# First attention: the order of a step's maxima and P times V on TensorE

### What is the reference?

```python
q = einsum('bqd,hd->bqh', rmsnorm(layernorm(x)) , wq)   # 32 heads x 16
k = einsum('bkd,hd->bkh', ctx, wk)                      # 8 heads x 16, repeated 4 times
v = einsum('bkd,hd->bkh', ctx, wv)
scores = einsum('bhqd,bhkd->bhqk', q, k) / sqrt(16)
attn = softmax(scores, axis=-1)
x = x + einsum('bqh,dh->bqd', einsum('bhqk,bhkd->bhqd', attn, v), wo)
# then: routed low-rank ffn, second attention (16 heads, 4 kv heads, dim 96), int8 ffn
```

### What was edited?

In a step of the first attention TensorE issues P times V of the step before it ahead of the step's maxima, and no longer behind them. The orders on ScalarE and VectorE, the ring of banks, the semaphores and all shapes stay.

```diff
                 if e + 1 < NE:
                     score(e + 1)
+                if e >= LAG:
+                    p_v(e - LAG)
                 for turn in plan[e]:
                     if turn[0] == "M":
                         take_turn(turn)
-                if e >= LAG:
-                    p_v(e - LAG)
                 for turn in plan[e]:
                     if turn[0] == "S":
                         take_turn(turn)
```

### What does the profiler show before the change?

How to read it: one execution, slowest core, us unless ns; L and a number is a source line. 1 busy time by engine, 2 the same in 40 slices (tenths; PEclk the granted TensorE clock), 3 DMA queues, 4 the chain that set the end, 5 groups by cost and what they waited for, 6 DMA issues and landing times. The chain is left out here.

```text
span 458.0 us, 7378 instructions; the slowest of 8 cores (447.5 to 458.0 us)
## 1 busy us (share of the span) xinstructions
PE 387.4 (85%) x2958; PEld 182.5 (40%) x2958; DVE 323.2 (71%) x473; ACT 259.6 (57%) x382; POOL 171.4 (37%) x154
## 2 busy tenths in 40 slices
PE   0679579999999999999996968979899989987764
PEld 0346332232333333333353436734445545542323
DVE  5957648988898788860155864978869898993354
ACT  3433226877777676777643414355687875972232
POOL 9138071211301232211303960025565765787020
PEclk9989889999999999999997999998999998998878
DMA  8977710000000000000049113001213121544000
GB/s 164 294 261 106 151 50 1 3 1 1 2 1 0 1 2 1 1 2 1 0 85 337 42 50 137 2 0 29 79 55 126 67 93 53 196 133 176 1 0 24
DMA packets 13958, 31.27 MB, mean 68 GB/s; under 512 B 1539, under 2 KB 3869, under 8 KB 13917
## 3 DMA queue, kind: packets, MB, share of 16 engines
q1 hardware_dynamic: 13923, 30.79, 23.4%
HBM read 29.17 MB, written 1.62 MB: 67 GB/s over the span
## 5 line engine op out<-in xcount | busy, mean ns | idle before, releaser
L474 DVE TENSOR_REDUCE a_mpart<-a_ps 128x2 f32<-128x1024 f32 x96 | 113.6, 1221 | 16.5 <-PE a_ps L592 15.2
L392 ACT ACTIVATE a_p<-a_ps 128x1024 f32<-128x1024 f32 (+1 forms) x104 | 104.7, 1022 | 35.6 <-PE a_ps L619 33.9
L1288 POOL TENSOR_TENSOR a_p<-a_p 128x512 f16<-128x512 f32 (+1 forms) x60 | 78.2, 1317 | 70.7 <-ACT a_p L1372 70.3
L633 PE MATMUL a_ps<-a_p,a_v 128*32 128x256 f32 (+1 forms) x832 | 66.2, 391 | 0.2 <-ACT a_p L392 0.2
L1595 PE MATMUL a_ps<-a_p,a_v 128*97 128x512 f16 (+1 forms) x180 | 51.1, 393 | 3.0 <-POOL a_p L1288 3.0
L1581 PE MATMUL a_ps<-a_q,a_k 98*128 98x512 f16 (+1 forms) x180 | 50.1, 388 | 0.8 <-ACT a_q L1352 0.8
L1426 DVE TENSOR_REDUCE a_mpart<-a_ps 128x1 f32<-128x512 f32 (+1 forms) x64 | 39.3, 637 | 15.7 <-PE a_ps L1552 15.0
L1371 ACT ACTIVATE a_p<-a_ps 128x512 f32<-128x512 f32 (+1 forms) x60 | 36.4, 607 | 20.7 <-PE a_ps L1595 19.4
L302 POOL TENSOR_SCALAR a_last_in<-a_pair_in 32x401 f32<-32x401 f32 (+1 forms) x12 | 6.3, 524 | 97.4 <-ACT a_pair_in L373 97.4
L619 PE MATMUL a_ps<-a_q,a_k 64*128 64x512 f16 (+1 forms) x208 | 40.7, 388 | 1.3 <-DVE a_mpart L474 1.0
L592 PE MATMUL a_ps<-a_k,a_q 64*128 64x512 f16 (+1 forms) x224 | 33.8, 334 | 5.9 <-ACT a_p L392 3.3
(11 more groups left out here) (239 smaller groups left out, 577.8 us busy)
## 6 DMA issues: line engine op xcount, KB each, us to landing
a_k<-in_ctxT SPq DMA_DIRECT2D x4, 800.5 KB, 14.6
f_wq_in<-in_wq SPq DMA_DIRECT2D x4, 768.0 KB, 12.8
a_stage<-in_wo SPq DMA_DIRECT2D x4, 768.0 KB, 6.0
f_raw<-in_Wd SPq DMA_DIRECT2D x4, 688.0 KB, 5.2
f_raw<-in_Wg SPq DMA_DIRECT2D x5, 512.0 KB, 3.5
f_raw<-in_Wu SPq DMA_DIRECT2D x5, 512.0 KB, 4.3
a_k<-a_k_parts SPq DMA_DIRECT2D x6, 200.1 KB, 7.4
a_v<-in_wq SPq DMA_DIRECT2D x1, 1024.0 KB, 21.2
```

The costliest lines, as they stand in the source:

```text
L392: act.activation(p_buf[0:n, e % NP, :, :], psum[0:n, bank:bank + 2, :], ACT.Exp, scale=float(HD) ** -0.5).then_inc(s_exp, 1)
L474: ins = dve.tensor_reduce(parts[:, :, m], psum[:, bank:bank + 2, 0:ln], AX, ALU.max)
L633: ins = pe.matmul(oT[row:row + VW, :], v_all[0:n, t, s * NG + g, :], p_buf[0:n, e % NP, s, r * QL:(r + 1) * QL], start=t == 0, stop=t == T ...
L1288: pool.tensor_tensor(p16[0:n, buf, 1, :], p32[0:n, buf, :], p16[0:n, buf, 0, :], ALU.subtract).then_inc(s_plo, 1)
```

### What were the times without the change?

| what | value |
|---|---|
| time, median of 3 runs | 461.09 us (459.56 to 476.43) |
| the profiled execution | 459.83 us |
| its span on the slowest core | 458.0 us (cores 447.5 to 458.0) |
| TensorE busy | 387.4 us, 85% |
| VectorE busy | 323.2 us, 71% |
| ScalarE busy | 259.6 us, 57% |
| GpSimd busy | 171.4 us, 37% |
| TensorE in 120 to 150 us of the span | 28.77 of 30 us |
| VectorE there | 25.84 us |
| ScalarE there | 22.85 us |

### Faster or slower?

The kernel now needs 2.0% more time.

| | before | with the change |
|---|---|---|
| time, median | 460.59 us | 469.43 us |
| ratio to before | | 1.0199 (95%: 1.0169 to 1.0229) |
| span of the profiled execution | 458.0 us | 467.4 us |
| TensorE busy | 387.4 us | 386.2 us |
| VectorE busy | 323.2 us | 323.7 us |

What follows compares the result with a forecast made beforehand. The prediction took TensorE as the first attention's engine without slack, held in turn by ScalarE and VectorE. Its terms, -9 us of ScalarE wait and +12 us of VectorE loop, gave +3 us: 464 us, range 456 to 473.

Steps and rivals of the forecast that it cites:

- the wait for ScalarE: First attention, ahead of the maxima: P times V fills TensorE's idle time; some 9 of 12.5 us come back.
- a loop that passes through VectorE: First attention's bank ring, over two steps: with P times V inside, 2.69 us instead of 2.04, or 1.35 a step.
- no work is added or removed: TensorE in the first attention: the new order changes no amount of work; no term was given for it.
- 60 plain steps: First-attention steps with maxima but no spare matmuls to hide the loop: 0.24 us each, 14 us at most.
- 2 for slack: Deduction from the loop's 14 us: an estimated 2 us is slack after spare steps and waiting paid already.
- Clock and transfers: Whole kernel: clock and transfers, like the later stages, were to stay as they are.

### Why the change cost 9 us where 3 were forecast

**The cause.** VectorE, above all where it makes the shift of a phase, that is, turns a phase's finished maxima into the two extra rows of the queries. With P times V ahead of the maxima, TensorE hands VectorE the maxima 0.65 us later after the scores in a step that had no wait (0.88 against 0.23 us), and 0.1 to 0.4 us later in one that had waited for ScalarE, while the scores of three steps on still wait for that reduction. With full reductions the loop of the first attention takes 168.2 us in the new order against 158.8 us in the old; with reductions of half the columns (0.69 instead of 1.22 us each) it takes 157.4 against 158.0 us. So 10.0 us of difference between the orders (9.4 + 0.6) hang on the length of VectorE's reductions, and the rest of the change is 0.6 us in its favour.

**The loss by terms.** The distance from the start of one group of TensorE's matmuls to the start of the next has a shortest value for each pair of kinds, among them 0.23 us from scores to maxima or back, 0.31 from either of them to P times V, 0.57 from P times V to any other but the matmuls of the shift (0.46). What a distance has beyond that is a wait. Summed over core 3 from the second scores of the loop to the last, in us:

| | before | with the change | difference | forecast |
|---|---|---|---|---|
| shortest distances of the order | 143.4 | 147.1 | +3.7 | 0 |
| wait ahead of the maxima (ScalarE) | 9.9 | 0.6 | -9.3 | -9 |
| wait ahead of the scores (VectorE) | 1.2 | 15.4 | +14.2 | +12 |
| wait ahead of P times V | 0.6 | 1.2 | +0.6 | 0 |

The differences add up to 9.2 us beside 9.4 in the loop. The names in brackets are the releasers that the trace gives. The steps of a phase are numbered 0 to 12 below; the shift's small matmuls run in step 9, and step 11 ends with the next phase's first scores.

**Right: what the change couples.** The forecast said that the wait for ScalarE is filled, worth 9 us, and that in exchange P times V enters a loop that passes through VectorE: scores, P times V, maxima, reduction, scores of two steps on, 2.69 us for two steps, 1.35 a step. Where nothing but reductions is in play the trace with the change shows that pace. The starts of three successive scores, 132.61, 133.96 and 135.25, are 1.35 and 1.29 us apart:

```profile
132.61 0.39 PE L619 MATMUL a_ps<-a_q,a_k 64*128 64x512 f16 x2
...
133.96 0.39 PE L619 MATMUL a_ps<-a_q,a_k 64*128 64x512 f16 x2
...
135.25 0.38 PE L619 MATMUL a_ps<-a_q,a_k 64*128 64x512 f16 x2
```

The Trainium skill, in "PSUM — Partial Sum Buffer", section "Engine vs sequencer instructions", says that the queues of ScalarE and VectorE are strict FIFO and that matmuls start and complete in program order. The trace agrees: in the old order P times V, whose exponentials were long done, stayed behind maxima that waited up to 0.4 us for ScalarE with TensorE idle, and with the change VectorE's copy of the shift at 130.60 us stays behind the reduction it had taken at 129.34.

**Right in size, but not kept whole: the gain.** The forecast took 9 us back, out of 12.5 us of idle time that the weight loads of the maxima showed with ScalarE as releaser. By the distances 9.3 us of that wait went. Idle time ahead of a weight load is a poor source for it all the same: loads run ahead and then stand. With the change the same row still has 32.1 us idle, 8.7 of them put down to ScalarE, where the matmuls behind show none. And a wait that goes shortens the loop only where no other ends beside it. In step 11 the old order waited 0.54 us for ScalarE, six times, while VectorE made the copy of the shift; with the change the same scores stand behind that copy. With half reductions, where the wait for VectorE is else nearly gone, that step was no shorter in the new order (1.68 against 1.67 us). The plain steps and those with the turn of an output were some 4.4 us shorter together, and that is what was kept of the 9 us, before the cost of the next paragraph in the steps with spare work or the shift. That VectorE's copy would take the place of ScalarE's wait was not in the forecast.

**Wrong: a cost put at nothing.** The forecast said that no work is added or removed, and gave TensorE's own sequence no term. But the old order kept scores and maxima side by side, two pairs of matmuls on half the rows each; there the maxima start 0.23 us after the scores, while P times V starts 0.31 us after either of them and the next matmuls 0.57 us after P times V. In a plain step the new order keeps such a neighbourhood, since the maxima stand next to the following scores. In a step with spare work, a shift or an output something comes between, and it is lost. By the shortest distances that is 22 x 0.09 us with spare work, 6 x 0.20 us with the shift (1.53 against 1.33) and 6 x 0.09 us with an output: 3.7 us. With the half reductions the first two kinds of step were 0.10 and 0.26 us longer. The Trainium skill, in "TensorEngine Tiling (Array Packing)", section "Key Properties", says that changing the tiling mode drains TensorE and that different tiles can work in parallel. The trace agrees in direction, by the 0.09 and 0.20 us; no run here shows which of the two properties they come from.

**Wrong: where the loop costs, and by 2 us how much.** The forecast spread 14 us at most evenly over 60 plain steps (52 were plain: 22 of the 86 with maxima had spare work, 6 the shift, 6 an output), less 2 for slack, and so charged 12; the wait ahead of the scores grew by 14.2 us. Near as the two are, that is in part luck, for only some 4 us of it are the forecast's loop in plain steps. The other 10.0 us lie in two steps of each of six phases, at the shift: 3.6 us in step 9 and 6.4 us in step 11. (3.3 of these 6.4 take the place of the wait for ScalarE told above.)

What there is of the plain loop shows best two steps behind the turn of an output (step 4), 2.7 us in six phases:

```profile
137.72 0.39 PE L592 MATMUL a_ps<-a_k,a_q 64*128 64x512 f16 x2
...
137.96 0.35 DVE L496 TENSOR_TENSOR a_attn<-a_ps,a_rec 128x64 f32<-128x64 f32 x2
138.23 2.35 DVE L474 TENSOR_REDUCE a_mpart<-a_ps 128x2 f32<-128x1024 f32 x2
...
139.51 0.39 PE L619 MATMUL a_ps<-a_q,a_k 64*128 64x512 f16 x2 [0.29 <-DVE a_mpart L474]
...
140.40 0.39 PE L592 MATMUL a_ps<-a_k,a_q 64*128 64x512 f16 x2
...
140.83 1.23 DVE L474 TENSOR_REDUCE a_mpart<-a_ps 128x2 f32<-128x1024 f32 x1 [0.25 <-PE a_ps L592]
```

The reduction began 0.51 us after its maxima (138.23 - 137.72, core 3), behind the norm of the output (line 496). Where VectorE is free it begins 0.43 us after them (140.83 - 140.40), so the norm accounts for 0.08 us, an estimate, of the 0.45 us that this step loses against its shortest length; the rest is the loop. Steps 3 and 4 of a phase took 1.12 + 1.57 = 2.69 us, which is the length that the forecast gave the loop for two steps. With half reductions step 4 fell to 1.11 us. Of the 10.0 us that halving took from the difference between the orders, 2.9 were in step 4, 3.2 in step 9 and 3.1 in step 11.

At the shift VectorE has more to do than reductions: the shift itself (in the boundary shown, from 146.16 to 147.23 us) and the copy of it (0.70 us). Before the change, the boundary went like this:

```profile
138.05 0.39 PE L619 MATMUL a_ps<-a_q,a_k 64*128 64x512 f16 x2
...
138.28 0.28 PE L592 MATMUL a_ps<-a_k,a_q 64*128 64x65 f16 x8
...
138.60 0.70 DVE L471 TENSOR_REDUCE a_mpart<-a_ps 128x8 f32<-128x520 f32 x1 [0.92 <-PE a_ps L592]
...
139.56 0.35 DVE L483 TENSOR_SCALAR a_mm<-a_negm 128x8 f16<-128x8 f32 x1
...
141.85 0.39 PE L619 MATMUL a_ps<-a_q,a_k 64*128 64x512 f16 x2
```

Here the last reduction of the phase began 0.55 us after the scores (138.60 - 138.05); with the change it began 1.23 us after them (145.43 - 144.20). These 0.68 us come at the head of a stretch that VectorE has filled. The stretch itself also grew: the second operation of the shift (line 483, the same shape) took 0.35 us before and 0.65 us with the change, and so it was on all cores and at the shifts of the first six phases, 0.34 to 0.36 us in each kernel that had this one step in the old order and 0.65 to 0.72 us in each that had it in the new. In the seventh phase, which makes no maxima after it, it was the reverse: 0.68 and 0.17 us. No run here shows why. The third scores on came 3.80 us after the first (141.85 - 138.05), and 4.22 us after them with the change (148.42 - 144.20).

Putting only the step of a phase's last maxima back in the old order, one of thirteen, shortened the loop by 3.6 us; putting only that step into the new order lengthened the old loop by 4.0 us. With that step and the four behind it put back the loop took 161.9 us, so two thirds of the loss lie there. Giving the copy of the shift to ScalarE, without touching TensorE's order, took 3.6 us off as well. These runs show that VectorE's work at the shift costs; they do not part the 0.68 us from the longer operation.

**The sum as measured:** -9.3 (ScalarE's wait) + 14.2 (VectorE) + 3.7 (TensorE's own sequence) + 0.6 (ahead of P times V) = +9.2 us, against 9.4 us in the loop. The forecast was -9 + 12 = +3. Of the 6 us between them 3.7 are the term put at nothing and 2.2 the loop. The range, 456 to 473 us, held the time; the direction was right and the size a third of what came. Clock and transfers played no part: the granted clock was 1.00 in every stretch of 15 us from 75 to 225 us, in both kernels.

### What carries over to other kernels?

When an order change delays the hand-over to an engine, look for the stretch in which that engine has more than its steady work, such as the boundary of a phase, and ask what waits at the end of it: VectorE was busy for 106 of 130 us in the old loop, and such a mean hides a stretch with hardly a gap; one step in thirteen carried four tenths of the loss here. Take the size of a wait from the distances between starts of matmuls, not from idle time in front of weight loads, and ask what else ends beside it before you count it as won. Give the engine's own sequence a term: the same matmuls in another order took 3.7 us more here. To learn which engine prices an order, cross the two orders with less work on the suspect: four loop lengths named VectorE.

### What did the runs show of the hardware?

Two pairs of matmuls on 64 rows each, scores and maxima, side by side cost less than the same four with something else between them: 0.10 us in a step with spare work (2.23 against 2.33 us), 0.20 us in one with the small matmuls of the shift (1.33 against 1.53 us, where nothing was waited for). VectorE's reduction of 1024 columns took 1222 ns and of 512 columns 691 ns; if the rest is proportional to the columns, 160 ns of either do not depend on them (2 x 691 - 1222, an estimate). An operation of VectorE on 128x8 elements, unchanged itself, took 0.35 us in one order of TensorE's matmuls and 0.65 to 0.72 us in the other, at six boundaries on all cores; the cause is open.
